# Attention max pass on full 128-row operands, three leading rounds instead of four, and a later side job

**Profile.** The page is one execution under the profiler, slowest core; times in us unless marked ns, Lnnn a source line. Parts: engine busy times, 40 slices in busy tenths (PEclk is TensorE's granted clock), DMA queues, the critical chain, the costliest instruction groups (busy, mean ns, idle before and its releaser), DMA issues.

```text
span 2813.4 us, 41039 instructions; the slowest of 8 cores (2807.8 to 2813.4 us)
## 1 busy us (share of the span) xinstructions
PE 2678.0 (95%) x13328; PEld 1157.2 (41%) x13328; DVE 1074.9 (38%) x1595; ACT 1055.0 (38%) x1923; POOL 408.8 (15%) x360
## 2 busy tenths in 40 slices
PE   4899999999999799999999999999999999999998
PEld 2233333333333244444444444444444444444443
DVE  5888878888999344011010010110100101101225
ACT  1577777777777730210211202102112021021125
POOL 2000000011100212020120120111101102011541
PEclk8899999999999999999999999999999999999999
DMA  8413112233321854891883785587389279288658
GB/s 135 61 37 66 50 46 58 61 72 71 62 65 39 155 116 74 135 147 37 136 124 54 122 124 83 94 120 116 63 119 149 43 123 143 38 136 129 169 157 292
DMA packets 153541, 282.72 MB, mean 100 GB/s; under 512 B 15232, under 2 KB 80896, under 8 KB 153344
## 3 DMA queue, kind: packets, MB, share of 16 engines
q0 software_dynamic: 126432, 212.86, 49.0%
q1 hardware_dynamic: 24608, 58.85, 6.3%
q10 hardware_dynamic: 2304, 8.39, 0.8%
HBM read 356.52 MB, written 75.50 MB: 154 GB/s over the span
## 4 chain that ended last, share of the span: by engine, by line
PE 84%; DVE 4%; DMA 4%; issue 4%; POOL 2%; ACT 2%; SPq 0%; DVEq 0%; ACTq 0%; POOLq 0%
PE ps L646 30%; PE ps L618 28%; PE ps L558 9%; PE ps L498 6%; PE ps L527 4%; PE ps L359 2%; DVE mx L876 2%; ACT E L1141 1%; DMA xTs<-xT 1%; PE ps L571 1%; PE ps L411 1%; PE ps L410 1%; DMA out<-y 1%; POOL l L1278 1%; DVE zt L708 1%
## 5 line engine op out<-in xcount | busy, mean ns | idle before, releaser
L646 PE MATMUL ps<-w2h,hT 128*128 128x512 bf16 x4096 | 896.9, 379 | 1.1 <-DVE y L1034 0.7
L618 PE MATMUL ps<-xinT,w1p 128*128 128x512 bf16 x4096 | 889.9, 379 | 3.9 <-DVE xinT L921 2.4
L1155 ACT ACTIVATE hT<-ps 128x512 bf16<-128x512 f32 x512 | 305.4, 597 | 1446.4 <-PE ps L618 1446.1
L876 DVE TENSOR_REDUCE mx<-ps 128x2 f32<-128x1024 f32 x512 | 609.3, 1220 | 25.2 <-PE ps L529 13.8
L1141 ACT ACTIVATE E<-ps 128x512 bf16<-128x512 f32 x1024 | 560.8, 593 | 148.8 <-PE ps L558 137.0
L618 PEld LDWEIGHTS ps<-xinT,w1p 128*128 128x128 bf16 x4096 | 398.5, 98 | 482.2 <-issue 4.7
L646 PEld LDWEIGHTS ps<-w2h,hT 128*128 128x128 bf16 x4096 | 397.5, 98 | 469.3 <-issue 1.7
L1034 DVE TENSOR_SCALAR y<-ps,g 128x512 f32<-128x512 f32 x120 | 90.1, 751 | 1021.1 <-PE ps L646 1019.9
L498 PE MATMUL ps<-E,lv 128*128 128x512 bf16 x1024 | 388.5, 379 | 10.4 <-ACT E L1141 5.0
L527 PE MATMUL ps<-latS,qs 64*128 64x512 bf16 x512 | 200.9, 393 | 42.8 <-DVE mx L876 21.7
L1338 POOL DMA_INDIRECT ffna<-y,ix x60 | 112.7, 1878 | 792.5 <-DVE y L1034 791.7
(11 more groups left out here) (195 smaller groups left out, 1267.4 us busy)
## 6 DMA issues: line engine op xcount, KB each, us to landing
w2h<-w POOLq DMA_DIRECT2D x15, 4096.0 KB, 33.3
w1p<-w POOLq DMA_DIRECT2D x29, 2048.0 KB, 18.4
xt<-x SPq DMA_DIRECT2D x32, 512.0 KB, 4.3
ffna<-zt SPq DMA_DIRECT2D x30, 512.0 KB, 3.1
l<-ffna SPq DMA_DIRECT2D x24, 512.0 KB, 9.6
xTs<-xT POOLq DMA_DIRECT2D x16, 512.0 KB, 20.5
out<-l ACTq DMA_DIRECT2D x16, 512.0 KB, 11.8
xg<-zt POOLq DMA_DIRECT2D x30, 256.0 KB, 4.5
```

Of the source, the lines that this page charges most:

```text
L618: mm = t.matmul(ps[n % 3], w1_sb[j // 8][:, k, (j % 8) * 128:(j % 8 + 1) * 128], xinT_sb[:, k, :], start=(k == 0), stop=(k == 7))
L646: mm = t.matmul(ps[3 + n % 2], hT_sb[:, fc, sp * 128:(sp + 1) * 128], w2_sb[dc][:, fc, :], start=(fc == 0), stop=(fc == 31))
L876: v.reduce_max(mx_sb[:, r2 // 2 % 2, :, r2 % 2 * 2 + j // 4, j % 4], pw[n % 2].rearrange("p (h k) -> p h k", h=2), axis=AX.X).then_inc(s_p ...
L1155: c.activation(out=hT_sb[:, j, :], in_=ps[n % 3], func=AF.Gelu).then_inc(s_ge, 1)
```

**Old kernel.**

| what | value |
| --- | --- |
| median time of 3 runs | 2815.66 us |
| profiled execution, its own time | 2815.27 us |
| its span on the slowest core, cores | 2813.4 us, 2807.8 to 2813.4 us |
| mean granted TensorE clock | 0.989 to 0.990 |
| busy: PE, VectorE, ScalarE, GpSimd | 2678.0, 1074.9, 1055.0, 408.8 us |
| the expert layer's two products (L618, L646) | 889.9 and 896.9 us |
| first and last score product of the attention (L558) | 97.5 and 980.7 us |

**Computes.**

```python
def attention(x, Wq, Wkv_down, Wk_up, Wv_up, Wo):      # 8 heads of 256, key/value latent of 64
    q = (x @ Wq.T).reshape(b, t, 8, 256)
    kv_latent = x @ Wkv_down.T
    k = (kv_latent @ Wk_up.T).reshape(b, t, 8, 256)
    v = (kv_latent @ Wv_up.T).reshape(b, t, 8, 256)
    scores = jnp.einsum('bqhd,bkhd->bhqk', q, k) * 256 ** -0.5
    out = jnp.einsum('bhqk,bkhd->bqhd', softmax(scores), v)
    return out.reshape(b, t, 2048) @ Wo.T
x = layernorm(x + attention(x))                        # x is 16 x 2048 x 1024
probs = softmax(x @ gate_w.T)                          # 8 experts
g, m = top_k(probs.transpose(0, 2, 1), 512)            # 512 tokens for each expert
h = gelu(x[m] @ w1, approximate=False) @ w2            # 1024 -> 4096 -> 1024
x = layernorm(x + scatter_add(g[..., None] * h))
```

**Modification.**

- The queries of every head now lie in rows 0 to 63 of their operand, and rows 64 to 127 hold zeros but for the row of maxima (row 64). The max pass multiplies the whole 128 rows with a new key operand `latZ` whose rows 64 to 127 are zero, and fills a tile with two products of 128 rows, one beside each score product, where two of 64 rows stood beside every other score product.
- A max pass now belongs to one head and a round of its own; its maxima are negated, transposed and stored each round for one head, where this was done every other round for two.
- Three leading rounds instead of four. The first input is loaded in two halves of the keys; the first leading round needs the first half alone, and the projections of the second half stand between its products. Key weight jobs move from rounds -4 to -2 to rounds -2 to 0, the second query job from round -3 to -1, the third from -1 to 0.
- The first side job of a round stands ahead of the fourth tile of the max pass instead of the third; VectorE does the small work of the round (digit search, moments, gate) ahead of the eviction of that job.
- The expert selection starts one round earlier, and the last three output tiles in the rounds one round later.

```diff
@@ -31,7 +31,7 @@
 BASE = 16512
 KB = 1024
 NZ = NB * 16
-DIG0 = 44
+DIG0 = 43
 
 
 
...
@@ -51,18 +51,26 @@
 
 
 
-
-LEAD = 4
+LEAD = 3
 NZ_LOOP = 28
 
 
 
+def max_item(s, j):
+    return (j // 4, j % 4, s + LEAD) if s < 2 - LEAD else (s + LEAD, j // 2, j % 2)
+
+
+def first_at(s):
+    return 0 if s == -1 else 3
+
+
+
 def q_step(m):
-    return -3 if m == 1 else 2 * m - 5
+    return m - 2 if m < 3 else 2 * m - 5
 
 
 def z_step(i):
-    return 10 + 2 * i if i < 25 else 34 + i
+    return 10 + 2 * i if i < 25 else 35 + i
 
 
 def first_job(s):
@@ -78,8 +86,8 @@
 
 
 def second_job(s):
-    if -4 <= s <= -2:
-        return ("a", s + 5)
+    if -2 <= s <= 0:
+        return ("a", s + 3)
     if 4 <= s <= 7:
         return ("wo", s - 4)
     if s == 8:
@@ -124,7 +132,7 @@
     no, act, dve = {}, [], []
     for s in range(-LEAD, NR):
         for j in range(8):
-            for key, job in ((("x", s, 1), first_job(s) if j == 2 else None),
+            for key, job in ((("x", s, 1), first_job(s) if j == first_at(s) else None),
                              (("x", s, 2), second_job(s) if j == 5 else None),
                              (("max", s, j), ("max", j) if s + LEAD < NR else None)):
                 if job is not None:
...
@@ -362,26 +370,32 @@
 
 
 
+            def latents(u, k):
+                t.wait_ge(s_xT0[u][k], 16)
+                for i in range(2):
+                    c0 = u * 1024 + i * 512
+                    mm = t.matmul(ps[2 - 2 * u + i][0:72, :], wkg_sb[:, k, :], xT_sb[0][:, k, c0:c0 + 512],
+                                  start=(k == 0), stop=(k == 7))
+                if k == 7:
+                    mm.then_inc(s_pj, 1)
+                for tq in range(8):
+                    tp = u * 8 + tq
+                    mm = t.matmul(ps[4 + tp // 4][:, tp % 4 * 72:(tp % 4 + 1) * 72],
+                                  xT_sb[0][:, k, tp * 128:(tp + 1) * 128], wkg_sb[:, k, :],
+                                  start=(k == 0 and tp % 4 == 0), stop=(k == 7 and tp % 4 == 3))
+                    if k == 7 and tp % 4 == 3:
+                        mm.then_inc(s_pj, 1)
+
+
             t.wait_ge(s_sm, 2 * 16)
             key_weights(pw[0], 0).then_inc(s_pj, 1)
             t.wait_ge(s_init, 13)
             t.wait_ge(s_pja, 1)
             for k in range(8):
-                t.wait_ge(s_xT0[k], 16)
-                for i in range(4):
-                    mm = t.matmul(ps[i][0:72, :], wkg_sb[:, k, :], xT_sb[0][:, k, i * 512:(i + 1) * 512],
-                                  start=(k == 0), stop=(k == 7))
-                if k == 7:
-                    mm.then_inc(s_pj, 1)
-                for tp in range(16):
-                    mm = t.matmul(ps[4 + tp // 4][:, tp % 4 * 72:(tp % 4 + 1) * 72],
-                                  xT_sb[0][:, k, tp * 128:(tp + 1) * 128], wkg_sb[:, k, :],
-                                  start=(k == 0 and tp % 4 == 0), stop=(k == 7 and tp % 4 == 3))
-                    if k == 7 and tp % 4 == 3:
-                        mm.then_inc(s_pj, 1)
+                latents(0, k)
             t.wait_ge(s_pjv, 1)
             queries(ps[4], 0).then_inc(s_pj, 1)
-            t.wait_ge(s_pja, 6)
+            t.wait_ge(s_pja, 4)
             t.wait_ge(s_pjv, 3)
             t.wait_ge(s_lz, 1)
             t.wait_ge(s_qz, 1)
...
@@ -489,10 +503,10 @@
 
                     if g >= 2:
                         t.wait_ge(s_nrm, g - 1)
-                    t.wait_ge(s_tc, min((g + 1) // 2 + 1, NR // 2))
+                    t.wait_ge(s_tc, min(g + 2, NR))
                     t.wait_ge(s_zd, tiles_upto(g - 1))
                     t.wait_ge(s_cv, min(max(g - DIG0, 0), NRAD + 2))
-                    if g == NR - 1:
+                    if g == DIG0 + NRAD + 4:
                         t.wait_ge(s_ix, 1)
                 t.wait_ge(s_exp, n + 1)
                 t.matmul(ps[6 + g % 2], lv_sb[b][:, kp, 64:192] if h % 2 == 0 else lv_sb[b][:, kp, 0:128],
@@ -502,37 +516,46 @@
                 t.wait_ge(s_bm, it + 1)
                 t.wait_ge(s_ix, it)
                 for tp in range(16):
-                    mm = t.matmul(bank[:, 0:20], B_sb[:, tp, :], R_sb[:, tp, :, :].rearrange("p a v -> p (a v)"),
+                    mm = t.matmul(bank[:, 64:84], B_sb[:, tp, :], R_sb[:, tp, :, :].rearrange("p a v -> p (a v)"),
                                   start=(tp == 0), stop=(tp == 15))
                 mm.then_inc(s_ij, 1)
 
             for s in range(-LEAD, NR):
                 r2 = s + LEAD
-                if r2 < NR and r2 >= 2:
+                if r2 < NR and r2 >= 4:
                     emptied(SLOT[("x", q_step(r2 // 2), 1)])
                 if r2 == RPB:
                     emptied(SLOT[("x", 25, 2)])
+                    t.wait_ge(s_lz, 3)
+                if s == 1 - LEAD:
+                    t.wait_ge(s_pja, 6)
                     t.wait_ge(s_lz, 2)
                 for kp in range(16):
-                    if kp == 4 and first_job(s) is not None:
+                    if kp == 2 * first_at(s) and first_job(s) is not None:
                         side_job(s, 1, first_job(s))
                     if kp == 10 and second_job(s) is not None:
                         side_job(s, 2, second_job(s))
+                    if s == -1 and kp == 0:
+                        emptied(SLOT[("x", -1, 1)])
                     if r2 < NR:
-
-                        ra, j, kc = r2 // 2 * 2, r2 % 2 * 2 + kp // 8, kp // 2 % 4
+                        r, j, kh = max_item(s, kp // 2)
+                        hb = kp % 2
+                        k0 = kh * 1024 + hb * 512
                         n = SLOT[("max", s, kp // 2)]
-                        if kp % 2 == 0:
+                        if hb == 0:
                             free_slot(n)
-                            t.matmul(pw[n % 2][:, 0:512], q_sb[0:64, ra % 8, j * 128:(j + 1) * 128],
-                                     latS[batch(r2)][0:64, kc * 512:(kc + 1) * 512], start=True, stop=True)
-                            t.matmul(pw[n % 2][:, 512:1024], q_sb[64:128, (ra + 1) % 8, j * 128:(j + 1) * 128],
-                                     latR[batch(r2)][64:128, kc * 512:(kc + 1) * 512], start=True,
-                                     stop=True).then_inc(s_p1, 1)
+                        mm = t.matmul(pw[n % 2][:, hb * 512:(hb + 1) * 512], q_sb[:, r % 8, j * 128:(j + 1) * 128],
+                                      latZ[batch(r)][:, k0:k0 + 512], start=True, stop=True)
+                        if hb == 1:
+                            mm.then_inc(s_p1, 1)
+                            if s == -LEAD:
+                                latents(1, kp // 2)
                     if kp == 9:
                         side = ps[6 + (s + 1) % 2]
                         if s >= 1:
                             t.wait_ge(s_nrm, s)
+                        if s == DIG0 + NRAD + 3:
+                            slot_list(0, side)
                         if DIG0 <= s < DIG0 + NRAD + 2:
                             selection(0, s - DIG0, side)
                         if first_job(s) is not None and first_job(s)[0] == "z":
@@ -540,22 +563,17 @@
                         if s == -2:
                             t.wait_ge(s_pjv, 5)
                             t.wait_ge(s_cst, 3 * 16)
-                        if s % 2 == 0 and -2 <= s < NR - 2:
-                            t.wait_ge(s_neg, (s + 2) // 2 + 1)
-                            for h in range(2):
-                                mm = t.transpose(psb[6 + (s + 1) % 2][:, h * 128:(h + 1) * 128], neg_sb[:, h, :],
-                                                 id_sb[:, :])
-                            mm.then_inc(s_tt, 1)
-                        if s == DIG0 + NRAD + 3:
-                            slot_list(0, side)
+                        if s >= -2 and s + 2 < NR:
+                            t.wait_ge(s_neg, s + 3)
+                            t.transpose(psb[6 + (s + 1) % 2][:, 0:128], neg_sb[:, s % 2, :],
+                                        id_sb[:, :]).then_inc(s_tt, 1)
                     if s >= 0:
                         n = s * 16 + kp
                         if kp == 0:
                             t.wait_ge(s_mr[s % 2], (s // 2 + 1) * 64)
                         if n >= 2:
                             t.wait_ge(s_exp, n - 1)
-                        lat = latS[batch(s)] if s % 2 == 0 else latR[batch(s)]
-                        t.matmul(ps[n % 2], lat[:, kp * 128:(kp + 1) * 128], q_sb[:, s % 8, :], start=True,
+                        t.matmul(ps[n % 2], latS[batch(s)][:, kp * 128:(kp + 1) * 128], q_sb[:, s % 8, :], start=True,
                                  stop=True).then_inc(s_s, 1)
                         if n >= 2:
                             pv(n - 2)
...
@@ -683,12 +700,10 @@
             for i in range(2):
                 v.wait_ge(s_pj, 3 + i)
                 natural(ps[4 + i], 0, i).then_inc(s_pjv, 1)
-            v.wait_ge(s_pja, 5)
```

(141 more changed lines are left out.)

**Forecast.** In the attention, PE was taken as nearly always occupied, VectorE close behind. Front -25 us, rounds -15 us, 3 to 4 us back for one more full round and a little for negations and copies: about -37 us, 2778 us (2750 to 2802).

**Effect.** The edit cost 1.1% of the run time.

The changed kernel takes 2847.43 us (median; 2847.19 to 2850.71) against 2815.55 us: ratio 1.0109, 95% interval 1.0078 to 1.014. It is slower by about 32 us, where 37 us less were forecast. The profiled execution has a span of 2849.0 us on core 6, against 2813.4 us on core 5 before.

What follows compares the result with a forecast made beforehand.

Steps and rivals of the forecast that it cites:

- 25 us gained at the front: Before round 0: first leading round starts on half the input at about 31 us; round 0 at about 72 us, -25 us.
- 15 us gained in the rounds: In 60 rounds, small work moved into VectorE's idle time before output evictions and evenly spaced scores save 0.25 us each, -15 us.
- 3 to 4 us given back: In the rounds: one more full round instead of a round without max pass costs 3 to 4 us.
- The products of 128 rows cost PE nothing: Max pass on PE: a 64-row pair already costs 0.44 us, like two 128-row products; pace stays about 1.30 us a tile.
- the strongest danger that the forecast named: Max pass on PE: if a pair really costs 0.32 us, 512 tiles each lose 0.11 us, 56 us, ending near 2845 us.

**Why the prediction was wrong.**

The forecast of 37 us less was added up from 25 us gained at the front, 15 us gained in the rounds, and 3 to 4 us given back.

**The main cause.** The time went up because PE and VectorE hand two PSUM slots to and fro between side jobs and max tiles, and the change lengthened both ways of that exchange. The first delay is in emptying: the side job of a round was moved from ahead of the third max tile to ahead of the fourth, and its eviction came to stand behind more VectorE work. In the digit rounds (rounds 42 to 57, nearly all with a step of the expert selection's digit search) this is the normalisation and the digit search, 2.2 us, and in every other round the moments as well, 2.6 us, while the side job itself keeps PE for only 1.73 us. The second delay is in filling: a max tile came to be filled by two products 0.64 us apart, where two products that start at the same time filled it before. PE's waits for side jobs in the digit rounds went from 4.7 to 23.0 us, and these rounds from 222.1 to 246.5 us. With the job put back ahead of the third tile they took 231.7 us, with the two products issued together 232.5 us, and with both 224.3 us. In the 17 rounds before them the same edits gave 235.7, 235.3 and 232.8 us, for 238.5 with the change and 231.4 before. Over rounds 1 to 63 the change took 910.7 us against 872.1; with the job put back 890.7, with the products together 885.1, and with both 874.8 us, so the two delays together are 35.9 of the 38.6 us lost there. Undone alone, the late filling gives back 25.6 us and the late job 20.0 us. With both edits, and ScalarE's squares at their old place, the kernel takes 2807 us, 0.4% under the kernel before (ratio 0.996, 0.9946 to 0.9974), instead of 1.1% over it. That last run keeps everything else of the change, the 128 rows, the three leading rounds, the per-round maxima.

**"The products of 128 rows cost PE nothing": right.** The forecast took from the starts of the matmuls that a pair of 64-row products cost 0.44 us, as much as two full ones. The timeline after shows one max, one score and one value product repeating after 0.64 to 0.65 us where nothing waits (max products at 849.38 and 850.02), so two of each after 1.30 us, as before. What goes with it can be seen in the weight loads of the kernel before. Timeline with PEld, the weight loads:

```profile
399.53 0.10 PEld L498 LDWEIGHTS ps<-E,lv 128*128 128x128 bf16 x1
...
399.65 0.38 PE L498 MATMUL ps<-E,lv 128*128 128x512 bf16 x1
399.98 0.09 PEld L527 LDWEIGHTS ps<-latS,qs 64*128 64x128 bf16 x1 [0.35 <-issue]
400.00 0.37 PE L527 MATMUL ps<-latS,qs 64*128 64x512 bf16 x1
400.01 0.09 PEld L529 LDWEIGHTS ps<-latR,qs 64*128 64x128 bf16 x1
400.01 0.39 PE L529 MATMUL ps<-latR,qs 64*128 64x512 bf16 x1
400.33 0.10 PEld L558 LDWEIGHTS ps<-qs,latS 128*128 128x128 bf16 x1 [0.23 <-issue]
```

A full load (399.53) is done before its product starts; the load of a 64-row product after a full one, and of a full one after the pair, starts only with the product, and the next start comes 0.31 to 0.35 us after the last instead of 0.22. That the late load is what makes the step long is a reading of these rows; no run tests it. The page "TensorE: Matmul & The Clock Gate" of the Trainium skill, in its part on packing small matmuls, says that tiles in different row groups run concurrently and start about 4 ns apart. The trace agrees: the two products of a pair start 3 to 6 ns apart in all but one of the 428 pairs before which PE did not wait. But a single pair between full products gains next to nothing here: most often 0.31 us pass from the full product before the pair and 0.32 us to the one behind it, 0.63 us in all, where two full products between them would make it three steps of 0.216 us, 0.65 us. So the strongest danger that the forecast named, 56 us on PE for the full products, did not come: with 128 rows and everything else but the two delays and the squares, rounds 1 to 63 take 875.9 us against 872.1 before. The time ended near the figure given for that danger (2845 us), but for another reason; that is chance.

**"Small work ahead of the eviction and evenly spaced scores save 0.25 us a round, 15 us": wrong, and this is the step that failed.** It rested on 7.7 us of VectorE idle ahead of four output evictions, about 1.9 us each, and took that idle time for room. It was not asked how much work would be put into it. In a digit round the kernel before had already put its digit search there (it ends 0.03 us before the eviction starts), and the change pushed in the normalisation and the moments on top, past the end of PE's job. The even spacing was read as a gain for ScalarE; what it did was delay the second half of every tile. VectorE's idle time ahead of its reductions rose from 25.2 to 108.0 us (36.0 with both edits), and in rounds 1 to 63 the kernel lost 38.6 us instead of gaining about 15. With the products together and the job back, those rounds take 874.8 us against 872.1 before. The only gain from the late place that a run shows is small: in the kernel before, the late job took rounds 1 to 24 from 335.6 to 334.4 us, and it lost more than that later.

**"The front gives 25 us": right in kind, too large.** Round 0 starts at 79.0 us instead of 97.5 on the slowest core, 18.5 us earlier. The term that was mis-sized is the landing of the input. The forecast put the first max product at 31 us and the end of the first leading round near 43; the product came at 40.8 us, and the next leading round began at 52.5. The two leading rounds after that took 13.3 us each, as forecast. The first half of the input, issued by 7.9 us, landed at 34.3 us and not at half of the time, though the transfers landed in the order of issue: from 16 to 25 and from 25 to 35 us the DMA moved 127 and 104 GB/s, where it moved 168 and 171 before. The whole input was there at 49.7 us instead of 40.7. Why the rate fell stays open: the packets are mostly of 2 KB now and were mostly of 4 KB, but from 41 to 50 us they moved at 185 GB/s in that size too. The forecast also had no term for round 0 itself, which now holds two side jobs more and takes 3.3 us more (16.2 for 12.9 us); what it put at 3 to 4 us was one more full round near the end, and the whole stretch behind round 58 grew by 1.4 us. The start of round 0 also scatters more over the cores, 76.7 to 84.1 us against 94.2 to 97.5, and the slowest core sets the time: in the profiled execution of the run at 2807 us it started at 84.2 us on the slowest core, 13.3 us ahead.

**The ends.** From the last logarithm to the expert layer it takes 7.0 us instead of 3.9, and on the slowest core the expert layer takes 1836.0 us instead of 1827.0. The forecast had nothing for either; they are 12 of the 36 us between the two spans. The first is most likely no matter of its own: from the logarithm in round 58 to the expert layer the change took 91.3 us, the kernel before 86.8, and the run with both edits 86.4 us, so that stretch as a whole came back with them. The second is no fixed price of the change: three cores of the same execution took 1825.6 us, and in the run at 2807 us all eight took 1825.3 to 1826.6 us. More than half of it is one standstill on the slowest core:

```profile
2174.63 1.87 PE L636 MATMUL ps<-xinT,w1p 128*128 128x512 bf16 x4 [5.44 <-ACT hT L1188]
```

ScalarE had stood still as well before it, for 9.19 us, and the granted clock was at its half (1.2 GHz) for 6.8 us from 2172.8 us on. The trace names nothing on the core that stopped ScalarE, so that stays open. A neighbour (core 7) shows the same at 2171.7 us, and the cores with 1825.6 us do not.

**The late job alone.** Put into the kernel before, the late job with the normalisation, the digit search and the moments ahead of its eviction costs 8 us (ratio 1.003), 6.3 of them in the digit rounds. With the tiles filled in two steps the same move costs 14.8 us there (231.7 to 246.5), with the tiles filled at once 8.2 us (224.3 to 232.5). In the digit rounds the two delays do more harm together than alone. The work does not become free by moving it behind the eviction: with the digit search and the moments there the kernel took 2844 us (2843.7 and 2845.3), and PE's waits for max tiles rose from 3.6 to 15.1 us.

**What to carry to other kernels.**

Where two engines pass few slots to and fro, write down for each slot how long it takes from free to full and from full to free, and count the work in front of every eviction against the time that the other engine is busy meanwhile; idle time seen before an eviction is room for at most that much. A product that is split to spread the load holds its slot until its last part, so spread only what fills a slot with time to spare. And compare a kernel round by round on one instruction that each round has once: such segments agreed within 0.4 us over the cores, where the total moved by 16 us from core to core.

**What the runs showed of the hardware.**

- Two products of 64 rows on different halves of the array start together (3 to 6 ns apart), yet a pair between products of 128 rows costs 0.41 to 0.44 us, as much as two full products (0.43 us). The weights of the pair are not loaded ahead (load at 399.98, product at 400.00), nor are those of the full product behind it (both at 400.33).
- With the input's 8 transfers of 512 KB split into 16 of 256 KB, in order of need, the first 2 MB landed at 32.4 to 35.3 us over the cores, where the first four whole transfers had landed at 26.6 to 28.2 us, and the last piece at 46.1 to 51.1 us against 39.3 to 41.9. The first half was issued by 7.9 us, so the memset of 3.5 us on GpSimd between the issues of the two halves does not explain it. From 25 to 35 us the slowest core's DMA moved 104 GB/s against 171 before, and from 41 to 50 us it moved 185 in packets of the same size; what set the rate was not tested.
